# Experts of a routed feed-forward layer: four result tiles with a semaphore each in place of two

## The chip, the cores and the metric

The kernel runs on one core of one Trainium2 chip. The metric is the device time of one execution in microseconds (us).

## What is computed

Sixteen clips of 500 frames by 80 features go through a small audio tower. The input is stacked with five taps, multiplied by a 128 wide convolution, passed through ReLU and normalised over the batch; then comes a layer of attention with 8 heads, then a block whose own attention has 8 heads of 16, and then its experts, which this case is about:

```python
h = _layernorm(x + o, ln1_g, ln1_b)
t = h.reshape(b * s, d)                               # 7936 tokens x 128
probs = jax.nn.softmax(t @ gate_W + gate_b, axis=-1)
idx = jnp.argmax(probs, axis=-1)                      # one of 8 experts
gw = jnp.max(probs, axis=-1)
hid = jax.nn.gelu(jnp.einsum('nd,edf->enf', t, W1) + b1[:, None, :])     # 128 -> 512
out_all = jnp.einsum('enf,efd->end', hid, W2) + b2[:, None, :]           # 512 -> 128
out = out_all of the expert idx, times gw             # cut to its meaning
return h + out                                        # added to the tower's own h
```

Everything is float32. There are N = 16 x 496 = 7936 tokens.

## The kernel before

All but the last part of the program is convolution and the two attentions, in loops over the 16 clips. While they run, each token's row (its 128 features `t`, its 128 residual values, its gate value and its own number) is scattered into the DRAM tensor `routed`, one region for each expert. What follows is the stage of the experts. VectorE makes a `table` of 39 tiles (`MT`) of 256 tokens (`TR`), each of one expert. A tile is worked on in these steps, where i is the tile and k = i % 8 its slot in a ring of `AHEAD` = 8 slots:

- SyncE fetches the 256 rows (`fetch_rows`, L371, into `xr[k]`) and the expert's weights (`fetch_weights`, L367, into `we[k]`). The first 8 tiles are fetched at once. After that `refill` (from L383) waits until tile i - 8 has landed in DRAM and fetches tile i into its slot.
- TensorE runs, for each i, `up(i + 1)` (8 matmuls, L770), `turn_x(i + 2)` (two transposes, L762) and `down(i)` (16 matmuls, L779, into one of two PSUM banks `po`). `turn_x` waits for both transfers of its tile, and `up(i)` for VectorE's copy of the turned rows `xf`.
- ScalarE applies GELU between `up` and `down` (`hidden`, L977).
- VectorE runs, for each i, `keep_x(i + 2)` (the copy of the turned rows out of PSUM, L1376) and then `finish(i)`: it adds the bias to what `down(i)` made (L1382), multiplies by the gate value (L1385) and adds the residual (L1387). All three write the result tile `y`.
- GpSimd runs `store(i)`: two indirect DMAs (L1531) that scatter the tile's 256 rows from `y` to their places in `out`.

The order on each engine is as written, so an instruction that waits holds all behind it. There are two result tiles, `y[0]` and `y[1]`, and two semaphores that count their DMAs' landings, `d_out[0]` and `d_out[1]`. The function `stored` (from L323) is the wait for them; `finish` and `store` both call it, so VectorE does not write `y[i % 2]` before tile i - 2 has landed. `refill` waits on the same semaphores for tile i - 8. SyncE waits for all of them at the end.

```python
def stored(eng, k, p):
    if not isinstance(p, int) or p:
        eng.wait_ge(d_out[k % 2], p * 16 * TC)      # p earlier tiles have used this y
```

`by_tile` (L302) writes such a sequence as a hardware loop of 8 tiles at a time and hands each step the number p.

Of the kernel before, what the change touches and what calls it, by code (L numbers as in the profile page):

```python
# [12 lines left out]
ALU = mybir.AluOpType  # L13
# [6 lines left out]
B, T, FIN, D, TAPS = 16, 500, 80, 128, 5  # L20
# [10 lines left out]
N = B * S  # L31
TR, TC = 256, 2
MT = N // TR + NE
KT = -(-N // TR)
CAP = (KT + 1) * TR
PAY = 2 * D + 2
AHEAD = 8
NOBODY = 1 << 20
EPS = 1e-5
RSQRT_SEED = float(0x5F3759DF)  # L40
# [65 lines left out]
def tower(nc, xt, conv_w, att1_w, att2_w, rows_w, moe_w, pads, consts, routed, out):  # L106
    with ExitStack() as whole:
        def sem(name):
            return whole.enter_context(nc.semaphore(name))

        def sb(name, shape, dt=F32, ctx=whole):
            return ctx.enter_context(nc.sbuf_tensor(name, shape, dt))
# [106 lines left out]
        a3 = ExitStack()  # L219
        xr = [sb(f"xr{i}", [128, TC, PAY], ctx=a3) for i in range(AHEAD)]  # L220
        we = [sb(f"we{i}", [128, M_END], ctx=a3) for i in range(AHEAD)]
        xf = [sb(f"xf{i}", [128, TR], ctx=a3) for i in range(2)]
        hid = [sb(f"hid{i}", [128, NC, TR], ctx=a3) for i in range(2)]
        y = [sb(f"y{i}", [128, TC, D], ctx=a3) for i in range(2)]
        a3.close()


# [2 lines left out]
        px, py, po = ps[:, 4, :], ps[:, 5, :], [ps[:, 6, :], ps[:, 7, :]]  # L230
# [6 lines left out]
        def tiles(bank, w=D):  # L237
# [3 lines left out]
        d_x = [sem(f"d_x{i}") for i in range(4)]  # L241
        d_cw, d_cst, d_a1, d_a2, d_rows = (sem(n) for n in ("d_cw", "d_cst", "d_a1", "d_a2", "d_rows"))
        d_routed, d_pad, d_fill = sem("d_routed"), sem("d_pad"), sem("d_fill")
        d_out = [sem("d_out0"), sem("d_out1")]
        d_tile = [sem(f"d_tile{i}") for i in range(AHEAD)]
        dve_step = sem("dve_step")
        held = sem("held")
# [26 lines left out]
        xt_made, xt_kept, hid_made, gelu_done, y_moe_made, y_moe_used, y_done = (sem(n) for n in (  # L274
            "xt_made", "xt_kept", "hid_made", "gelu_done", "y_moe_made", "y_moe_used", "y_done"))
# [18 lines left out]
        def hold(eng):  # L294

            eng.sem_inc(held, 1)

        def arrived(i, k):

            return (i - k) * (32 // AHEAD) + 32  # L300

        def by_tile(eng, work, first=0, last=MT, step=None, per=0):  # L302


            rounds = last // AHEAD
            with eng.Fori(first // AHEAD, rounds) as r:
                if step:
                    step.loop(r - first // AHEAD, per * AHEAD)
                for k in range(AHEAD):
                    work(r * AHEAD + k, k, r * (AHEAD // 2) + k // 2)  # L310
                if step:
                    step.end(rounds - first // AHEAD)
            for k in range(last % AHEAD):
                work(rounds * AHEAD + k, k, rounds * (AHEAD // 2) + k // 2)

        def fill_regions(eng, experts):

            eng.wait_ge(counted, 1)
            for e in experts:
                end = eng.value_load(runs_i[0:1, e:e + 1], min_val=0, max_val=NE * CAP)  # L320
                eng.dma_start(routed[bass.ds(end, TR), :].rearrange("(p t) n -> p (t n)", t=TC), pad[:, :]).then_inc(d_fill, 16)

        def stored(eng, k, p):  # L323

            if not isinstance(p, int) or p:
                eng.wait_ge(d_out[k % 2], p * 16 * TC)

        def feat_b(b):
            return feat[:, bass.ds(b * S, S)]
# [9 lines left out]
        def groups_in(h, a, b):  # L339

            return [w // 3 for w, _, _, last in pieces(h)[a:b] if last and (w % 3 == 2 or w == SEG - 1)]
# [5 lines left out]
        @block.sync  # L347
        def _(sp):
            sp.dma_start(cw[:, :], conv_w).then_inc(d_cw, 16)
            for i in range(4):  # L350
                n = B * T // 4
                sp.dma_start(xin[:, i * n:(i + 1) * n], xt[:, i * n:(i + 1) * n]).then_inc(d_x[i], 16)
            sp.dma_start(cst[:, :], consts).then_inc(d_cst, 16)
            sp.dma_start(rows[:, :], rows_w).then_inc(d_rows, 16)
            sp.dma_start(raw, att1_w[:, 0:A_WLT]).then_inc(d_a1, 16)
            sp.dma_start(wlt[:, :, :].rearrange("p c n -> p (c n)"), att1_w[:, A_WLT:A_END]).then_inc(d_a1, 16)
            sp.dma_start(pad[:, :], pads).then_inc(d_pad, 16)
            sp.dma_start(w2a[:, :], att2_w).then_inc(d_a2, 16)

            sp.wait_ge(d_pad, 16)  # L360
            sp.dma_start(routed[NE * CAP:NE * CAP + TR, :].rearrange("(p t) n -> p (t n)", t=TC), pad[:, :]).then_inc(d_fill, 16)

            fill_regions(sp, range(NE // 2))

            def fetch_weights(i, k):
                whose_w = sp.value_load(table[0:1, 1, bass.ds(i, 1)], min_val=0, max_val=(NE - 1) * 128)
                sp.dma_start(we[k][:, :], moe_w[bass.ds(whose_w, 128), :]).then_inc(d_tile[k], 16)  # L367

            def fetch_rows(i, k):
                first = sp.value_load(table[0:1, 0, bass.ds(i, 1)], min_val=0, max_val=NE * CAP)  # L370
                sp.dma_start(xr[k][:, :, :].rearrange("p t n -> p (t n)"),  # L371
                             routed[bass.ds(first, TR), :].rearrange("(p t) n -> p (t n)", t=TC)).then_inc(d_tile[k], 16)


            sp.wait_ge(table_made, 1)
            sp.wait_ge(d_routed, 16 * NT * B)
            for i in range(AHEAD):
                fetch_weights(i, i)
                if i == 0:
                    sp.wait_ge(d_fill, 16 * (NE + 1))  # L380
                fetch_rows(i, i)

            def refill(i, k, p):  # L383

                sp.wait_ge(d_out[k % 2], (p - AHEAD // 2 + 1) * 16 * TC)
                fetch_rows(i, k)
                fetch_weights(i, k)

            by_tile(sp, refill, AHEAD)
            sp.wait_ge(d_out[0], (MT + 1) // 2 * 16 * TC)  # L390
            sp.wait_ge(d_out[1], MT // 2 * 16 * TC)

        @block.tensor
        def _(pe):
# [392 lines left out]
            def tile(i, k, p):  # L787
                up(i + 1, (k + 1) % AHEAD)
                turn_x(i + 2, (k + 2) % AHEAD)
                down(i, k)  # L790

            by_tile(pe, tile, last=MT - 2)
            up(MT - 1, (MT - 1) % AHEAD)
            down(MT - 2, (MT - 2) % AHEAD)
# [3 lines left out]
        def _(act):  # L798
# [173 lines left out]
            def hidden(i, k, p):  # L972

                act.wait_ge(y_moe_made, 2 + i - 1)
                for c in range(NC):
                    act.wait_ge(hid_made, i * NC + c + 1)
                    act.activation(hid[k % 2][:, c, :], sc[:, c, 0:TR], ACT.Gelu_apprx_tanh,  # L977
                                   bias=we[k][:, M_B1 + c:M_B1 + c + 1]).then_inc(gelu_done, 1)

            by_tile(act, hidden)  # L980

        @block.vector
        def _(dve):
# [5 lines left out]
            step = Steps(dve, dve_step)  # L989
# [384 lines left out]
            def keep_x(i, k):  # L1374
                dve.wait_ge(xt_made, i + 1)
                dve.tensor_copy(xf[k % 2][:, :], (px, py)[k % 2][:, 0:TR]).then_inc(xt_kept, 1)  # L1376

            def finish(i, k, p):
                dve.wait_ge(y_moe_made, 2 + i + 1)

                stored(dve, k, p)
                dve.tensor_tensor(y[k % 2][:, :, :], po[k % 2][:, 0:TC * D].rearrange("p (t n) -> p t n", t=TC),  # L1382
                                  we[k][:, M_B2:M_B2 + D].unsqueeze(1).broadcast_to([128, TC, D]), ALU.add).then_inc(y_moe_used, 1)
                dve.wait_ge(y_moe_used, 2 + i + 1)
                step.did(dve.tensor_tensor(y[k % 2][:, :, :], y[k % 2][:, :, :], xr[k][:, :, 2 * D:2 * D + 1].broadcast_to([128, TC, D]), ALU.mult))  # L1385
                step.wait()
                dve.tensor_tensor(y[k % 2][:, :, :], y[k % 2][:, :, :], xr[k][:, :, D:2 * D], ALU.add).then_inc(y_done, 1)  # L1387

            def tile(i, k, p):
                keep_x(i + 2, (k + 2) % AHEAD)  # L1390
                finish(i, k, p)
# [2 lines left out]
            keep_x(1, 1)  # L1394

            for k in range(AHEAD):
                tile(k, k, k // 2)
            by_tile(dve, tile, AHEAD, MT - 2, step, 1)
            for i in (MT - 2, MT - 1):
                finish(i, i % AHEAD, i // 2)  # L1400

        @block.gpsimd
        def _(pool):
            step = Steps(pool, pool_step)
# [120 lines left out]
            def store(i, k, p):  # L1525
                pool.wait_ge(y_done, i + 1)

                stored(pool, k, p)
                hold(pool)
                for t in range(TC):  # L1530
                    pool.indirect_dma_start(out_rows, bass.IndirectOffsetOnAxis(ap=xr[k][:, t, 2 * D + 1:2 * D + 2].bitcast(I32), axis=0),  # L1531
                                            y[k % 2][:, t, :], None, bounds_check=N - 1, oob_is_err=False).then_inc(d_out[k % 2], 16)

            for k in range(AHEAD):
                store(k, k, k // 2)
            by_tile(pool, store, AHEAD)


# [74 lines left out]
```

## Time and profile before

| | us |
|---|---|
| median of 3 runs | 2526.69 |
| lowest and highest of them | 2521.1 and 2529.13 |
| the profiled execution, its own time | 2524.14 |
| its span, from the first to the last instruction | 2522.3 |

The profiled execution is one of the same kernel, 2.55 us below the median. The page of the profile gives each engine's busy time and the chain of work that ended last. Waits say who waited for whom. The timeline lists instructions in order of time, merged where the same one repeats, with the idle time before it in brackets. PE is TensorE's matmuls, DVE is VectorE, ACT ScalarE, POOL GpSimd, and SPq the queue on which SyncE issues DMAs. The stage of the experts runs from about 2339 us to the end of the span.

### The profile page before, as it was taken

What the parts mean: (1) busy time and instruction counts of PE and PEld (TensorE: products, weight loads), DVE (VectorE), ACT (ScalarE), POOL (GpSimd) and SP (SyncE); (2) the same over time, 40 slices, a digit from 0 to 9 for tenths busy, and PEclk for the clock granted to TensorE, in tenths of its full rate; (3) what the DMA queues carried; (4) which work ended last, traced back from release to release, by engine and by line L of the source; (5) the groups of instructions that cost most, each with busy time, mean ns of one, the idle gap of its engine ahead of it and who ended that gap; (6) DMA issues with size and microseconds to landing.
All of it is one profiled execution on the core that took longest, in us unless ns stands there. A gap on an engine that the chain in (4) does not pass through costs nothing.

```text
span 2522.3 us, 41988 instructions
## 1 busy us (share of the span) xinstructions
PE 2351.8 (93%) x13937; PEld 1900.2 (75%) x13937; DVE 1545.8 (61%) x3081; ACT 1200.7 (48%) x1751; POOL 402.7 (16%) x602
## 2 busy tenths in 40 slices
PE   8689999999999999999999997999999999995797
PEld 3378988899889989988988895666666565663786
DVE  1565665565557555755575556778778678774333
ACT  2454444444445443544454434666566565562343
POOL 1000000000000000000000001133233233233344
PEclk9689999999999999999999998999999999997898
DMA  3000000000000000000000000000000000001774
GB/s 111 0 1 1 1 0 0 0 0 0 0 0 0 0 0 0 0 0 0 0 0 0 0 0 1 1 17 8 8 16 8 8 16 8 8 16 46 240 228 133
DMA packets 25717, 55.31 MB, mean 22 GB/s; under 512 B 10198, under 2 KB 10204, under 8 KB 25552
## 3 DMA queue, kind: packets, MB, share of 16 engines
q1 hardware_dynamic: 13392, 41.42, 5.3%
q0 software_dynamic: 11712, 12.37, 1.9%
q10 hardware_dynamic: 576, 1.06, 0.1%
q8 instruction: 20, 0.33, 0.1%
q14 instruction: 17, 0.14, 0.0%
HBM read 40.10 MB, written 15.68 MB: 22 GB/s over the span
## 4 chain that ended last, share of the span: by engine, by line
PE 70%; DVE 15%; issue 7%; DMA 4%; POOL 3%; ACT 1%; DVEq 1%; POOLq 0%; SPq 0%; ACTq 0%
PE ps L501 22%; PE ps L512 10%; DVE mx L1205 5%; PE ps L488 5%; PE ps L474 5%; PE ps L489 5%; PE ps L447 3%; DMA out<-y,xr 3%; PE ps L409 3%; PE ps L449 3%; PE ps L448 3%; PE ps L629 2%; PE ps L613 2%; PE ps L614 2%; PE ps L481 1%
## 5 line engine op out<-in xcount | busy, mean ns | idle before, releaser
L501 PE MATMUL ps<-val,prob 124*128 124x129 f32 x4864 | 606.0, 275 | 0.2 <-ACT prob L855 0.2
L501 PEld LDWEIGHTS ps<-val,prob 124*128 124x128 f32 x4864 | 591.9, 192 | 18.4 <-ACT prob L855 0.4
L1137 DVE TENSOR_REDUCE mx<-ps 124x2 f32<-124x992 f32 x256 | 292.9, 1186 | 141.8 <-PE ps L474 141.8
L855 ACT ACTIVATE prob<-ps 124x992 f32<-124x992 f32 x256 | 243.4, 998 | 250.2 <-PE ps L489 250.2
L1205 DVE TENSOR_REDUCE mx<-ps 124x2 f32<-124x992 f32 x258 | 294.2, 1180 | 3.7 <-PE ps L598 1.7
L1412 POOL MEMSET prob<- 124x64 f32 (+6 forms) x224 | 70.1, 313 | 1410.8 <-PE ps L481 1394.3
L914 ACT ACTIVATE prob<-ps 124x992 f32<-124x992 f32 x256 | 246.6, 993 | 75.8 <-PE ps L614 73.6
L512 PE MATMUL ps<-wlt,mixed 128*124 128x128 f32 x1024 | 240.7, 397 | 10.9 <-DVE mixed L1113 10.9
L512 PEld LDWEIGHTS ps<-wlt,mixed 128*124 128x124 f32 x1024 | 237.7, 328 | 13.9 <-DVE mixed L1113 13.9
L613 PE MATMUL ps<-qb,kb 128*124 128x496 f32 x512 | 211.1, 412 | 24.8 <-DVE mx L1205 15.7
L488 PE MATMUL ps<-xb,yb 68*124 68x496 f32 x512 | 210.1, 410 | 0.8 <-DVE xb L1118 0.8
L873 ACT COPY val<-ps 124x512 f32<-124x512 f32 x128 | 75.1, 587 | 268.9 <-PE ps L449 261.5
L489 PE MATMUL ps<-xa,ya 128*124 128x496 f32 x512 | 198.4, 387 | 0.0
L614 PE MATMUL ps<-qa,ka 128*124 128x496 f32 x512 | 198.0, 387 | 0.0
L613 PEld LDWEIGHTS ps<-qb,kb 128*124 128x124 f32 x512 | 94.4, 184 | 92.2 <-issue 39.3
L847 ACT CAST xa<-ps 64x496 fp32r<-64x496 f32 x129 | 73.0, 566 | 188.2 <-PE ps L449 188.2
L1127 DVE TENSOR_TENSOR toks<-toks,ps 124x512 f32 (+1 forms) x16 | 11.0, 688 | 243.9 <-PE ps L512 243.9
L1118 DVE TENSOR_TENSOR xb<-ps,cst 4x496 fp32r<-4x496 f32 x128 | 86.0, 672 | 115.7 <-PE ps L481 115.7
L598 PE MATMUL ps<-ka,qa 128*124 128x496 f32 x516 | 151.6, 416 | 2.4 <-DVE kb L1192 2.4
L474 PE MATMUL ps<-ya,xa 128*124 128x496 f32 x512 | 146.8, 409 | 3.2 <-DVE xa L1103 3.2
L1113 DVE TENSOR_TENSOR mixed<-ps,rden 128x384 f32<-128x384 f32 (+1 forms) x176 | 144.7, 822 | 6.1
L1118 DVE TENSOR_TENSOR qb<-ps,cst 4x496 fp32r<-4x496 f32 x128 | 85.8, 670 | 66.2 <-PE ps L603 41.9
(184 smaller groups left out, 3687.6 us busy)
## 6 DMA issues: line engine op xcount, KB each, us to landing
we<-in_moe_w SPq DMA_DIRECT2D x39, 578.0 KB, 4.8
xr<-routed SPq DMA_DIRECT2D x39, 258.0 KB, 4.1
toks<-in_xt SPq DMA_DIRECT2D x4, 750.0 KB, 9.5
routed<-pad SPq DMA_DIRECT2D x5, 258.0 KB, 4.1
out<-y,xr POOLq DMA_INDIRECT x78, 3.7
routed<-pad ACTq DMA_DIRECT2D x4, 258.0 KB, 4.3
mixed<-in_att_w SPq DMA_DIRECT2D x1, 1024.0 KB, 19.2
routed<-pay,place_i POOLq DMA_INDIRECT x64, 4.2
```

What stands on the lines that cost most here:

```text
L474: mm = pe.matmul(sc[0:R, t, 0:S], xa[k][:, t * R:(t + 1) * R], ya[k][:, :], start=True, stop=True)
L488: pe.matmul(sc[0:R, t, 0:S], yb[k][0:E1 + NT, tok], xb[k][0:E1 + NT, :], start=True, stop=False)
L489: mm = pe.matmul(sc[0:R, t, 0:S], ya[k][:, tok], xa[k][:, :], start=False, stop=True)
L501: mm = pe.matmul(bank[:, at:at + D + 1], prob[h % 2][:, t, col:col + 128], val[:, t, h, :], start=opens and t == 0, stop=closes and t == N ...
L512: mm = pe.matmul(tiles(py)[:, t, :], mixed[:, a:a + H1 * (R - 1) + 1:H1], wlt[:, c, :], start=c == 0, stop=c == H1 - 1)
L613: pe.matmul(dst, kb[g][:, tok], qb[j][:, :], start=True, stop=False)
L614: mm = pe.matmul(dst, ka[g][:, tok], qa[j][:, :], start=False, stop=True)
L855: act.activation(prob[h % 2][:, 2 * half:2 * half + 2, offset(h):offset(h) + S], sc[0:R, 2 * half:2 * half + 2, 0:S], ACT.Exp, scale=1.0 / ...
L914: act.activation(prob2[j][:, 2 * half:2 * half + 2, :], pair[PAIR[use + half]][0:R, :, 0:S], ACT.Exp, scale=float(E2) ** -0.5).then_inc(ex ...
L1118: dve.tensor_tensor(dst[rows_, :].rearrange("p (t n) -> p t n", t=NT), bank[rows_, 0:R].unsqueeze(1).broadcast_to([NT, NT, R]), cst[rows_, ...
L1137: dve.tensor_reduce(mx1[:, 64 + 2 * half:66 + 2 * half], sc[0:R, 2 * half:2 * half + 2, 0:S], AX.X, ALU.max).then_inc(max_done, 1)
L1205: dve.tensor_reduce(mx[:, 2 * half:2 * half + 2], pair[PAIR[use + half]][0:R, :, 0:S], AX.X, ALU.max).then_inc(max2_done, 1)
```

## The change

There are four result tiles and four semaphores, one for each. Every `k % 2` that chooses a `y` or a `d_out` becomes `k % YB`, and the number of earlier uses p is counted in fours instead of twos. `po`, `xf` and `hid` stay at two. Nothing is added or taken away among the matmuls, VectorE's operations or the DMAs. SyncE's last wait is on four semaphores.

```diff
+YB = 4
-        y = [sb(f"y{i}", [128, TC, D], ctx=a3) for i in range(2)]
+        y = [sb(f"y{i}", [128, TC, D], ctx=a3) for i in range(YB)]
-        d_out = [sem("d_out0"), sem("d_out1")]
+        d_out = [sem(f"d_out{i}") for i in range(YB)]
-                    work(r * AHEAD + k, k, r * (AHEAD // 2) + k // 2)
+                    work(r * AHEAD + k, k, r * (AHEAD // YB) + k // YB)
...
-                eng.wait_ge(d_out[k % 2], p * 16 * TC)
+                eng.wait_ge(d_out[k % YB], p * 16 * TC)
...
-                sp.wait_ge(d_out[k % 2], (p - AHEAD // 2 + 1) * 16 * TC)
+                sp.wait_ge(d_out[k % YB], (p - AHEAD // YB + 1) * 16 * TC)
...
-            sp.wait_ge(d_out[0], (MT + 1) // 2 * 16 * TC)
-            sp.wait_ge(d_out[1], MT // 2 * 16 * TC)
+            for i in range(YB):
+                sp.wait_ge(d_out[i], len(range(i, MT, YB)) * 16 * TC)
...
-                dve.tensor_tensor(y[k % 2][:, :, :], po[k % 2][:, 0:TC * D].rearrange("p (t n) -> p t n", t=TC),
+                dve.tensor_tensor(y[k % YB][:, :, :], po[k % 2][:, 0:TC * D].rearrange("p (t n) -> p t n", t=TC),
...
-                                            y[k % 2][:, t, :], None, bounds_check=N - 1, oob_is_err=False).then_inc(d_out[k % 2], 16)
+                                            y[k % YB][:, t, :], None, bounds_check=N - 1, oob_is_err=False).then_inc(d_out[k % YB], 16)
```

On VectorE, in the tiles 2 to 4 that stand ahead of the loop, the order before is this (the names after the operation are what it writes and reads, and in brackets stand the semaphores that it waits for):

```order
L1376 COPY xf0<-ps 128x256 [waits xt_made]
L1382 TENSOR_TENSOR y0<-ps,we2 128x256 [waits d_out0,y_moe_made]
L1385 TENSOR_TENSOR y0<-y0,xr2 128x256 [waits y_moe_used]
L1387 TENSOR_TENSOR y0<-y0,xr2 128x256 [waits dve_step]
L1376 COPY xf1<-ps 128x256 [waits xt_made]
L1382 TENSOR_TENSOR y1<-ps,we3 128x256 [waits d_out1,y_moe_made]
...
L1382 TENSOR_TENSOR y0<-ps,we4 128x256 [waits d_out0,y_moe_made]
```

and with the change, in the same tiles:

```order
L1377 COPY xf0<-ps 128x256 [waits xt_made]
L1383 TENSOR_TENSOR y2<-ps,we2 128x256 [waits y_moe_made]
L1386 TENSOR_TENSOR y2<-y2,xr2 128x256 [waits y_moe_used]
L1388 TENSOR_TENSOR y2<-y2,xr2 128x256 [waits dve_step]
L1377 COPY xf1<-ps 128x256 [waits xt_made]
L1383 TENSOR_TENSOR y3<-ps,we3 128x256 [waits y_moe_made]
...
L1383 TENSOR_TENSOR y0<-ps,we4 128x256 [waits d_out0,y_moe_made]
```

No instruction moved. The wait for a landing (`d_out0`, `d_out1`) is gone from tiles 2 and 3, and in tile 4 `d_out0` now counts tile 0 and no longer tile 2. All line numbers after L37 are one higher in the changed file.

## Rows read from the trace of the kernel before

**Rows 1.** The page: busy us (share) xinstructions, and the chain that ended last by engine

```profile
PE 2351.8 (93%) x13937; PEld 1900.2 (75%) x13937; DVE 1545.8 (61%) x3081; ACT 1200.7 (48%) x1751; POOL 402.7 (16%) x602
PE 70%; DVE 15%; issue 7%; DMA 4%; POOL 3%; ACT 1%; DVEq 1%; POOLq 0%; SPq 0%; ACTq 0%
```

**Rows 2.** Waits from 2344 to 2523 us: us in total, times, longest us

```profile
DVE y L1382 <- DMA out<-y,xr: 62.6, 19, 5.6
...
PE ps L762 <- DMA xr<-routed: 25.7, 1, 25.7
...
PE ps L770 <- DVE xf L1376: 12.5, 14, 2.3
```

**Rows 3.** Timeline of PE: start us, us, line and operation; tiles that ran without a pause

```profile
2353.99 1.89 PE L770 MATMUL ps<-xf,we 128*128 128x256 f32 x8
...
2357.73 1.89 PE L770 MATMUL ps<-xf,we 128*128 128x256 f32 x8
...
2376.40 1.89 PE L770 MATMUL ps<-xf,we 128*128 128x256 f32 x8
```

**Rows 4.** Timeline of PE: the first pause, the longest, and the last two `up`

```profile
2380.70 1.99 PE L770 MATMUL ps<-xf,we 128*128 128x256 f32 x8 [0.40 <-DVE xf L1376]
...
2491.73 3.26 PE L770 MATMUL ps<-xf,we 128*128 128x256 f32 x8 [2.31 <-DVE xf L1376]
...
2497.24 1.89 PE L770 MATMUL ps<-xf,we 128*128 128x256 f32 x8
...
2504.70 1.89 PE L770 MATMUL ps<-xf,we 128*128 128x256 f32 x8
```

**Rows 5.** Timeline of DVE, one pair of tiles (even, odd, next even)

```profile
2437.74 0.43 DVE L1382 TENSOR_TENSOR y<-ps,we 128x256 f32<-128x256 f32 x1 [4.15 <-DMA out<-y,xr]
...
2439.39 0.42 DVE L1382 TENSOR_TENSOR y<-ps,we 128x256 f32<-128x256 f32 x1
...
2446.47 0.42 DVE L1382 TENSOR_TENSOR y<-ps,we 128x256 f32<-128x256 f32 x1 [4.25 <-DMA out<-y,xr]
```

**Rows 6.** Timeline of POOL, the two stores of the even tile of that pair

```profile
2440.05 1.07 POOL L1531 DMA_INDIRECT out<-y,xr  x1 [3.80 <-DVE y L1387]
2441.43 0.97 POOL L1531 DMA_INDIRECT out<-y,xr  x1 [0.30 <-issue]
```

**Rows 7.** Stretches: us, busy by engine, granted PE clock, DMA share, GB/s

```profile
2356.00:2373.00 17.00, 17.00 (x123) 15.95 (x123) 7.26 (x18) 7.48 (x17) 8.31 (x9) 1.00 0.66 215
...
2375.00:2490.00 115.00, 105.34 (x716) 96.17 (x715) 42.70 (x106) 50.91 (x112) 53.50 (x54) 1.00 0.74 232
```

**Rows 8.** DMA from 2373 to 2475 us: queue, packets, MB, share of 16 engines

```profile
q1 hardware_dynamic: 6978, 20.70, 66.8%
q0 software_dynamic: 1536, 2.85, 7.3%
...
we<-in_moe_w SPq DMA_DIRECT2D x24, 578.0 KB, 5.0
```

**Rows 9.** Instructions of the tile we: DMA to landing

```profile
DMA to landing us min/median/max: 3.7/4.8/5.8
```

**Rows 10.** Timeline of SP's queue, the refill for tile 12, and of DVE, tile 6's landing wait

```profile
2379.61 0.34 SPq L371 DMA_DIRECT2D xr<-routed  x1
2381.13 0.34 SPq L367 DMA_DIRECT2D we<-in_moe_w  x1
...
2378.87 0.43 DVE L1382 TENSOR_TENSOR y<-ps,we 128x256 f32<-128x256 f32 x1 [3.63 <-DMA out<-y,xr]
```

**Rows 11.** Instructions of the tensor out: count, duration ns min/median/max

```profile
L1531 POOL DMA_INDIRECT out<-y,xr x78: 969/972/1161, 2356.4 to 2514.5; - x78
```

**Rows 12.** The tail: DVE's last `finish`, and POOL's last two stores

```profile
2510.62 0.42 DVE L1382 TENSOR_TENSOR y<-ps,we 128x256 f32<-128x256 f32 x1 [0.86 <-DMA out<-y,xr]
...
2513.21 0.97 POOL L1531 DMA_INDIRECT out<-y,xr  x1 [0.30 <-issue]
2514.49 0.97 POOL L1531 DMA_INDIRECT out<-y,xr  x1 [0.30 <-issue]
```

More of the change, by code:

```diff
@@ L313, in by_tile @@
             for k in range(last % AHEAD):
-                work(rounds * AHEAD + k, k, rounds * (AHEAD // 2) + k // 2)
+                work(rounds * AHEAD + k, k, rounds * (AHEAD // YB) + k // YB)
         def fill_regions(eng, experts):
@@ L1381, in finish @@
                 stored(dve, k, p)
-                dve.tensor_tensor(y[k % 2][:, :, :], po[k % 2][:, 0:TC * D].rearrange("p (t n) -> p t n", t=TC),
+                dve.tensor_tensor(y[k % YB][:, :, :], po[k % 2][:, 0:TC * D].rearrange("p (t n) -> p t n", t=TC),
                                   we[k][:, M_B2:M_B2 + D].unsqueeze(1).broadcast_to([128, TC, D]), ALU.add).then_inc(y_moe_used, 1)
                 dve.wait_ge(y_moe_used, 2 + i + 1)
-                step.did(dve.tensor_tensor(y[k % 2][:, :, :], y[k % 2][:, :, :], xr[k][:, :, 2 * D:2 * D + 1].broadcast_to([128, TC, D]), ALU.mult))
+                step.did(dve.tensor_tensor(y[k % YB][:, :, :], y[k % YB][:, :, :], xr[k][:, :, 2 * D:2 * D + 1].broadcast_to([128, TC, D]), ALU.mult))
                 step.wait()
-                dve.tensor_tensor(y[k % 2][:, :, :], y[k % 2][:, :, :], xr[k][:, :, D:2 * D], ALU.add).then_inc(y_done, 1)
+                dve.tensor_tensor(y[k % YB][:, :, :], y[k % YB][:, :, :], xr[k][:, :, D:2 * D], ALU.add).then_inc(y_done, 1)
             def tile(i, k, p):
@@ L1396, in _ @@
             for k in range(AHEAD):
-                tile(k, k, k // 2)
+                tile(k, k, k // YB)
             by_tile(dve, tile, AHEAD, MT - 2, step, 1)
             for i in (MT - 2, MT - 1):
-                finish(i, i % AHEAD, i // 2)
+                finish(i, i % AHEAD, i // YB)
         @block.gpsimd
@@ L1531, in store @@
                     pool.indirect_dma_start(out_rows, bass.IndirectOffsetOnAxis(ap=xr[k][:, t, 2 * D + 1:2 * D + 2].bitcast(I32), axis=0),
-                                            y[k % 2][:, t, :], None, bounds_check=N - 1, oob_is_err=False).then_inc(d_out[k % 2], 16)
+                                            y[k % YB][:, t, :], None, bounds_check=N - 1, oob_is_err=False).then_inc(d_out[k % YB], 16)
             for k in range(AHEAD):
-                store(k, k, k // 2)
+                store(k, k, k // YB)
             by_tile(pool, store, AHEAD)
```

## The prediction

> **What bounds the kernel now.** I read the page first. TensorE is busy for 93% of the span and carries 70% of the chain that ended last; the DMAs and VectorE carry 4% and 15% [rows 1]. A change of buffers in one stage can only be worth what TensorE waits for there, so everything before 2344 us stays as it is: the change touches none of it.
>
> In the waits of the stage of the experts [rows 2] the reader sees two things. VectorE waited 62.6 us, 19 times, for the landing of a result tile. TensorE waited 12.5 us in 14 pieces for VectorE's copy `xf`, and once, at the start, for a fetch. So the fetches are never late after the first, and TensorE's pauses come through VectorE. The path is: `finish(i)` holds VectorE until tile i - 2 has landed; behind it in VectorE's order stands `keep_x(i + 3)`, whose copy `up(i + 3)` needs.
>
> The timeline of TensorE gives the two paces. From 2353.99 to 2376.40 there are six tiles without a pause: (2376.40 - 2353.99) / 6 = **3.735 us a tile** [rows 3]. From 2353.99 to the last `up` at 2504.70 there are 36 tile steps in 150.71 us, 4.19 a tile [rows 3, 4]. Twelve of the pauses lie in between, the first 0.40 us, the longest 2.31.
>
> Why VectorE waits can be added up on one even tile. `finish` starts at 2437.74; POOL's first store starts 2.31 later (2440.05), its second 1.38 after that (2441.43), and the next even tile's `finish` is released at 2446.47, 5.04 after the second [rows 5, 6]. The loop is 8.73 us, against 2 x 3.735 = 7.47 for two tiles of TensorE. Two buffers miss by 1.26 us a pair.
>
> **The change part by part.**
>
> *Four result tiles.* The same loop of 8.73 us now has 4 x 3.735 = 14.94 us. It fits with 6.2 us to spare, so VectorE's landing wait should end almost everywhere, and so should the pauses of TensorE. What is late next? VectorE has four operations of some 0.43 us a tile, 1.7 us. POOL issues two stores, each 0.97 us and 0.30 before it [rows 6], 2.5 us a tile. Both are under 3.735, so TensorE's own pace is next, and it is a floor: the matmuls are the same. The sum:
>
> - 36 steps x 3.735 = 134.5 us in place of 150.7: **-16.3 us**. Of this, some 11.4 us are the idle times themselves (12.5 less the 1.1 of the first two tiles, which stay). The rest is the restart behind each pause and a lower clock after the longest: the `up` at 2491.73 takes 3.26 us where others take 1.89, and the step to 2497.24 is 5.51 us, 1.8 over pace [rows 4]. The granted clock is 1.00 (the level of 2.4 GHz) in the stretches ahead of it, the one without a pause included [rows 7], so I let it stay there.
>
> *The tail.* VectorE's last `finish` waited 0.86 us for a landing; that wait ends. But POOL issues the last four stores back to back, the last two at 2513.21 and 2514.49 [rows 12], and these follow from tile 37's result, not from the wait. **0**, bounds -0.9 (the whole wait) and 0.
>
> *Waits and registers.* `refill`, `finish` and `store` each wait as often as before, on other semaphores. SyncE's final wait names four instead of two, all but one of them long passed. I cost this at nothing; no row has a price for two more passed semaphores, and one POOL gap of 0.30 us [rows 6] is the nearest upper bound. On the other side nothing excludes a gain of the same size, since the program has two rows fewer on SyncE, VectorE and POOL.
>
> *Refills come sooner.* They are released by the same landings, which now come at TensorE's pace. With unpaused TensorE, tile 4's `down` ends when `up(6)` starts, 2353.99 + 4 x 3.735 = 2368.93. Landed 0.2 + 8.73 later, 2377.86. The profile issues the rows 0.74 and the weights 2.26 us after the release at 2378.87 [rows 10], so the weights go out at 2380.12 and land within 3.7 to 5.8 us [rows 9], at the latest 2385.9. They are needed behind `up(11)`, which starts at 2387.61 and takes 1.89: 2389.5. Spare: 3.6 us, so **0**. This is the thinnest cover in the argument.
>
> *DMA load.* From 2373 to 2475 us the engines were busy (66.8 + 7.3)% of 102 us, for 24 tiles: 3.15 us a tile [rows 8]. At 3.735 a tile this is 84%, up from 74% [rows 7]. It fits, with 0.6 us.
>
> A rule stands against the price of the landing. The rows give 5.04 us from the start of the second store to the release. The Trainium skill, DMA: Bandwidth & Descriptors, section Anatomy of one DMA — SWDGE (gpsimd) path, fits a transfer issued from GpSimd as about 2.0 us + bytes / 436e3. By it, the 64 KB of one store make an estimated 2.15 us, the loop would be 2.31 + 1.38 + 0.97 + 2.15 = 6.8 us, under 7.47, and there would be no wait to remove: 2524. The trace disagrees (62.6 us of such waits), and I go by the trace.
>
> Sum: 2524.14 - 16.3 = 2507.8 us for the profiled execution. That execution was 2.55 us below the median of the runs, and from the median the sum is 2510.4. Between the two I take **2509 us**.
>
> **The rivals.**
>
> 1. *The gain is partly given back to late transfers.* For: DMA share rises to 84% and stores share the engines with fetches; the longest fetch took 5.8 us against a spare of 3.6. Against: no fetch but the first was late, in tiles without a pause too [rows 2, 3]. If each step were set by a DMA cost of 3.95 us in place of 3.15, the 36 steps would take 142.2 us: -8.5, **2516 to 2518**.
> 2. *Nothing changes.* The loop through the landing is not the bound, or DMA work a tile is really 4.1 us and takes the wait's place. For: 62.6 us of VectorE's wait are worth only 12.5 on TensorE. Against: rows 5 and 6 close the loop to the tenth. **2521 to 2529**. Here too stands the rule of the fit above, and that the build keeps two counters; its order names `d_out0` to `d_out3`, which speaks against that.
> 3. *Slower: the ring of eight slots becomes the bound.* A slot is used again after: `down` ends, 0.2 + 8.73 to land, 0.74 + 1.52 to issue, 5.8 to land, 17.0 in all, and three steps less 1.89 from `turn_x` to the end of its `down`, 9.3: 26.3 us, against 8 x 3.735 = 29.9. It decides from 3.6 us more. Eight stores could be in flight where four were, and land later among fetches. The stage is slower than before when the 28 steps of refilled tiles exceed (150.7 - 29.9) / 28 = 4.31 us, so when those 17.0 us grow to 5 x 4.31 + 1.89 = 23.5. With both landings doubled (27.8 us) a step is 5.2 and the time **2548**. Against: only some 8.9 / 3.735, between two and three, tiles are in flight at once, hardly more than now.
> 4. *Slower: VectorE holds up POOL's stores.* A POOL store with VectorE at work beside it took 1161 ns at most, 972 in the median [rows 11]. Two of the longest with their gaps are 2.9 us a tile, under 3.735, so by the rows nothing comes of it. The Trainium skill, SBUF — State Buffer, section Who interferes with whom, says that an instruction of VectorE in a two-port mode blocks GpSimd's descriptor writing for its whole length; the page tells of a DMA of some 620 ns that takes 3100. By that factor of five an estimate is 10.3 us a tile and over 200 us more. VectorE was busy 42.7 of 115 us in this stage already [rows 7], and no store shows it.
>
> **How the numbers follow.** About 0.3%, 7.6 us, is what a measurement of this kernel can tell from no change. My forecast has 0.85; rival 1 has 0.08 (a quarter of it within 0.3%, where little is left of the gain), rival 2 0.04, rivals 3 and 4 together 0.03. The forecast's own range is 2509 with the 2.6 us between execution and median on the low side, its floor 2504, and up to 2515 when some pauses remain. With rival 1 the range that should hold it 8 times in 10 is **2503 to 2518**. Faster 0.89 (0.85 less 0.02 for pauses that stay, plus 0.06), the same 0.08, slower 0.03.
>
> **What would show it.** In the changed profile: VectorE's wait for `out` under 3 us; TensorE's wait for `xf` near 1.1 us, from the first two tiles alone; starts of `up` 3.73 us apart from first to last; granted clock 1.00 until the tail; DMA share about 0.83 in the stage; POOL's last store about 2498. Waits of TensorE at L763 for a fetch would show rival 1 or 3, by their size. A `finish` that still waits for `out` would show landings over 14 us, and my loop wrong. A pause of TensorE without either would mean a bound that I have not seen.

## The result and the profile after

| | before | with the change |
|---|---|---|
| median of 5 runs each, us | 2523.66 | 2511.05 |
| lowest and highest | 2521.1 and 2529.13 | 2507.67 and 2513.66 |
| the profiled execution, its own time | 2524.14 | 2513.48 |
| its span | 2522.3 | 2511.6 |

The ratio is 0.9947, with a 95% interval of 0.9931 to 0.9964: 13.4 us less, between 9.1 and 17.4. The kernel is faster, by somewhat less than the 16.3 us of the sum. The median, 2511.05, is 2 us above the forecast of 2509.

The page's chain that ended last, by engine, answers to [rows 1]:

```profile
PE 75%; DVE 13%; issue 6%; POOL 3%; ACT 1%; DMA 1%; DVEq 1%; POOLq 0%; ACTq 0%; SPq 0%
```

TensorE's share rose by five points, and that of the DMAs fell from 4% to 1%. The waits of the stage of the experts, the lines that answer to [rows 2]:

```profile
DVE y L1383 <- PE ps L780: 53.7, 39, 2.2
...
PE ps L763 <- DMA xr<-routed: 25.9, 1, 25.9
...
PE ps L771 <- DVE xf L1377: 1.1, 2, 0.6
```

VectorE waits for TensorE in all 39 tiles, and for a landing in none. TensorE's wait for `xf` is 1.1 us, that of the first two tiles. The timeline of TensorE, from the first transposes to the last `up` (start us, us, line and operation):

```profile
2347.81 0.69 PE L763 MATMUL ps<-cst,xr 128*128 128x128 f32 x2 [25.93 <-DMA xr<-routed]
2349.01 3.78 PE L771 MATMUL ps<-xf,we 128*128 128x256 f32 x8 [0.52 <-DVE xf L1377]
...
2353.83 3.78 PE L771 MATMUL ps<-xf,we 128*128 128x256 f32 x8 [0.61 <-DVE xf L1377]
...
2359.61 1.89 PE L771 MATMUL ps<-xf,we 128*128 128x256 f32 x8
...
2494.04 1.89 PE L771 MATMUL ps<-xf,we 128*128 128x256 f32 x8
```

From 2359.61 to 2494.04 are 36 steps in 134.43 us, 3.734 each, where the profile before has 150.71 [rows 3, 4]. That is the whole -16.3 us. But the span fell by 10.7 only, and the rows say where the other 5.6 us are. The first transposes start at 2347.81 in place of 2344.62, 3.2 us later, and from them to 2359.61 it takes 11.8 us in place of 9.4. There the second `up` took 3.78 us as the first did; in the timeline before, it took 1.99. The stretches tell why (us, busy by engine, granted clock, DMA share, GB/s); the first line is of the kernel before, the others are of the changed one:

```profile
2350.00:2355.00 5.00, 4.84 (x31) 4.48 (x32) 1.21 (x4) 2.14 (x5) 0.00 (x0) 1.00 1.03 400
...
2350.00:2355.00 5.00, 4.39 (x12) 3.14 (x11) 0.42 (x1) 1.90 (x4) 0.00 (x0) 0.50 1.01 382
...
2373.00:2475.00 102.00, 102.00 (x715) 95.12 (x714) 46.24 (x109) 51.17 (x112) 53.43 (x55) 1.00 0.85 259
```

After the idle time of 25.9 us TensorE begins at a granted clock of 0.50, the level of 1.2 GHz, and it stayed there for both first tiles in this execution. The idle time did not bring it down: it stood at 0.50 from 2300 us on, while TensorE still worked. Then it holds 1.00. Both 3.2 and 2.4 us lie ahead of any instruction whose order or wait differs, and 3.0 of the 3.2 are there before the stage begins: the first of POOL's last four sends of routed rows starts at 2324.12 in place of 2321.12. What follows the last `up` takes 17.6 us in both.

### The profile page after: what moved, and what is told of

It is laid out like the page before. It is cut to its first block, busy times and chain, and to the rows that moved or that the text cites. A ratio compares the mean times of both kernels' runs of the same rounds, so it can differ in the third digit from the quotient of the medians.

```text
span 2511.6 us, 41975 instructions
## 1 busy us (share of the span) xinstructions
PE 2350.9 (94%) x13937; PEld 1901.0 (76%) x13937; DVE 1548.2 (62%) x3081; ACT 1201.0 (48%) x1751; POOL 402.2 (16%) x602
## 4 chain that ended last, share of the span: by engine, by line
PE 75%; DVE 13%; issue 6%; POOL 3%; ACT 1%; DMA 1%; DVEq 1%; POOLq 0%; ACTq 0%; SPq 0%
PE ps L502 22%; PE ps L513 10%; DVE mx L1206 5%; PE ps L489 5%; PE ps L490 5%; PE ps L475 5%; PE ps L448 3%; PE ps L771 3%; PE ps L410 3%; PE ps L780 3%; PE ps L450 3%; PE ps L449 3%; PE ps L630 2%; PE ps L614 2%; PE ps L615 2%
## 5 line engine op out<-in xcount | busy, mean ns | idle before, releaser
L513 PEld LDWEIGHTS ps<-wlt,mixed 128*124 128x124 f32 x1024 | 237.7, 328 | 13.9 <-DVE mixed L1114 13.9
```

Source lines behind the costliest of these rows:

```text
L513: mm = pe.matmul(tiles(py)[:, t, :], mixed[:, a:a + H1 * (R - 1) + 1:H1], wlt[:, c, :], start=c == 0, stop=c == H1 - 1)
```

## Experiments

Twelve profiles of eleven kernels. Two of these are copies, one of the kernel with the change and one, profiled twice, of the kernel before. Of each profile I took the same three numbers: the start of the first transposes, the 36 steps from the third `up` to the last, and the waits.

**The changed kernel once more.** No edit.

> The changed kernel once more, as it is. Two accounts of why its median came out 12.6 us under the one before while the stage's 36 steps became 16.3 us shorter. Chance: the start of the stage (first transpose at 2347.8 us against 2344.6, and two slow first tiles) differs from execution to execution; then this profile's first transpose lies anywhere from 2343 to 2349, the steps are 134.4 us again, and the ratio to the kernel before is 0.9935 (-16.3 us), within 0.992 to 0.996. Systematic: the change itself delays the start; then the first transpose is at 2347 to 2349 again, the first two tiles are slow again, and the ratio is 0.9958 (-10.7 us).

Ratio 0.9947 (0.9928 to 0.9966). First transposes at 2345.20, 12.1 us from there to the third `up`, 36 steps in 134.43 us. The steps repeat exactly; the start does not. Neither account was met whole: the first transposes came 2.6 us sooner, as chance allows, but the two slow first tiles came again.

**Which wait it was.** Two kernels put one wait of the old kind back into the changed one:

```diff
+        def stored_two(eng, k, p):
+            n = p + 1 if k % YB >= 2 else p
+            if not isinstance(p, int) or n:
+                eng.wait_ge(d_out[(k - 2) % YB], n * 16 * TC)
...
-                stored(dve, k, p)                  # first kernel: VectorE
+                stored_two(dve, k, p)
...
-                stored(pool, k, p)                 # second kernel: POOL
+                stored_two(pool, k, p)
```

> The changed kernel, but VectorE waits for tile i - 2 in place of i - 4 before it writes a result tile; POOL and the refills wait as in the changed kernel. If the whole gain comes from VectorE's wait for a landing: 36 steps back at 150 to 151 us, TensorE waiting some 12 us for xf, and the time of the kernel before (ratio 0.998 to 1.002). If something else of the change (new addresses, four counters, the refills' or POOL's waits) makes the gain: steps of 3.735 us and ratio near 0.995.

> The changed kernel, but POOL waits for tile i - 2 before it stores tile i, VectorE for i - 4. Theory: POOL's own loop is 1.3 + some 5 us from store to landing, 6.4 us, under the 7.47 us of two tiles, so nothing waits: steps 134.4 us, ratio as of the changed kernel, 0.993 to 0.996. Rival (it is POOL's wait that paced the kernel before, and VectorE only followed): steps near 150 us and ratio 0.998 to 1.002.

With VectorE waiting for tile i - 2 the gain is gone: ratio 1.0005 (0.9991 to 1.0019), 36 steps in 145.3 us. With POOL waiting for it the gain stays: 0.9941 (0.9919 to 0.9964), 134.43 us, although POOL did wait for a landing once, 1.5 us. Waits in the first of the two (in total, times, longest):

```profile
DVE y L1389 <- DMA out<-y,xr: 46.5, 14, 4.8
...
PE ps L777 <- DVE xf L1383: 9.7, 11, 1.6
```

It is VectorE's wait alone, and neither the four addresses nor the counters. The steps were somewhat shorter than the 150 to 151 us that I had expected, and no account had foreseen that; more below.

**Is it the order on VectorE?** The kernel before, with the copy `xf` on ScalarE and not in front of `finish`:

```diff
+            def keep_x(i, k):                      # in the part of ScalarE; VectorE's is gone
+                act.wait_ge(xt_made, i + 1)
...
+                act.copy(xf[k % 2][:, :], (px, py)[k % 2][:, 0:TR]).then_inc(xt_kept, 1)
...
+                hidden(i, k, p)
+                keep_x(i + 1, (k + 1) % AHEAD)
```

> The kernel before, two result tiles, but the copy xf is made by ScalarE, so that VectorE's wait for a landing no longer stands ahead of it. Theory (the loop through two result tiles sets the rate, 8.4 to 8.7 us for two tiles, whatever the copy waits for): TensorE waits somewhere else, before down for y_moe_used, the 36 steps stay at 145 to 152 us, ratio 0.996 to 1.003. Rival (VectorE's order is at fault: the wait harms only because the copy is queued behind it): steps 134 to 138 us and ratio near 0.995.

Ratio 1.0003 (0.9988 to 1.0018), 36 steps in 147.4 us. The end after the last `up` was 20.9 us in place of 17.6, so the whole time says less here than the steps. The waits:

```profile
DVE y L1389 <- DMA out<-y,xr: 101.2, 25, 6.7
...
PE ps L779 <- DVE y L1389: 11.3, 10, 1.6
```

TensorE's 11.3 us now stand before `down` (L779), for the PSUM bank that `finish` empties. The loop through two result tiles sets the rate, and the instruction at which TensorE meets it does not matter. The path over `xf` that I described is true of the trace before, but the gain does not depend on it.

**The loop, shortened.** The kernel before with the first of two stores alone; half of the output rows are not written.

```diff
-                eng.wait_ge(d_out[k % 2], p * 16 * TC)
+                eng.wait_ge(d_out[k % 2], p * 16)      # so too in the waits of SyncE
...
-                for t in range(TC):
+                for t in range(1):
                     pool.indirect_dma_start(out_rows, ...
```

> The kernel before, two result tiles, but only the first of each tile's two stores is issued (half of the output rows are not written). The loop loses the 1.38 us between the stores: 8.73 - 1.38 = 7.35 us, just under 7.47. Theory (loop against two steps of TensorE): nearly all pauses go, 36 steps take 134.5 to 138 us, and the tail is 1.3 to 2.6 us shorter: ratio 0.992 to 0.995. Rival (it is the load on the DMA engines that paces the stage: 128 KB of 1 MB a tile is stored, and half of it is gone): a step goes from 4.19 by 6% at most to 3.93, 36 steps take over 141 us, ratio 0.996 to 0.998.

Ratio 0.9926 (0.991 to 0.9943), and 36 steps in 134.43 us with two result tiles. VectorE waited for no landing:

```profile
DVE y L1382 <- PE ps L779: 54.2, 39, 2.2
```

A shorter loop ends every pause. The DMA load fell as well, by 64 KB a tile, but the rate did not stop at the 3.93 us that a share of 6% would give. The loop came down by more than the 1.38 us, so the 7.35 us were not what this kernel had. From `finish` to the fetch of the rows that its landing released it took 6.9 us in the mean of the 30 tiles from the second refill on; less about 0.8 from release to fetch (0.70 to 0.98 for the even tiles of the kernel before, in its three profiles), the landing came some 6.1 us after `finish`, an estimate. A store landed 3.2 us after its issue in the median, where it took 3.5 to 3.9 in the three profiles of the kernel before.

The end after the last `up` was 12.4 us in place of 17.6, 5.2 less, where 1.3 to 2.6 were expected. Of this, 2.0 us are POOL's last store, which starts 7.8 us after the last `up` in place of 9.8. The other 3.2 lie behind its start: from there to the end it takes 4.6 us in place of 7.8, and what makes that difference stays open.

**The ring of eight slots.** The prediction called the spare of the fetches its thinnest cover, 3.6 us. Two kernels let a refill wait for tile i - 7 and i - 6:

```diff
-                sp.wait_ge(d_out[k % YB], (p - AHEAD // YB + 1) * 16 * TC)
+                sp.wait_ge(d_out[(k - 7) % YB], (p - (k % YB < 3)) * 16 * TC)
...
+                sp.wait_ge(d_out[(k - 6) % YB], (p - (k % YB < 2)) * 16 * TC)
```

> The changed kernel, but a refill for tile i waits until tile i - 7 has landed and not i - 8, so each fetch goes out 3.735 us later. The prediction's spare for fetches was 3.6 us at the longest landing and 4.6 at the median. If that is right: the fetches are just in time, TensorE waits for them 0 to 5 us in all in the stage behind the first, 36 steps take 134.5 to 139 us, ratio 0.993 to 0.997. If the spare is larger than I think (over 5 us): no wait at all, 134.4 us. If it is nearly used up already: waits from the first refill on, steps over 4 us, ratio over 0.998.

> The same, but a refill waits for tile i - 6: 7.47 us later than in the changed kernel. By the prediction's sum for the ring, 5 steps less 1.89 us plus 17.0 us of latency for 8 slots becomes 17.0 - 1.89 = 3 steps for 6 slots: 5.0 us a step at the longest landing of fetches, 4.7 at the median (16.0 us). 30 refilled steps then cost 29 to 38 us over 3.735: 36 steps take 163 to 172 us, TensorE waits for xr or we, ratio to the kernel before 1.005 to 1.009. If the ring had much more spare than 3.6 us: under 150 us and ratio under 1.0.

With seven slots in use: ratio 0.9949 (0.9933 to 0.9966), 134.43 us, and no wait for a fetch after the first, as expected for a spare of over 5 us and not for one of 3.6. With six: 1.0013 (1.0003 to 1.0023), 36 steps in 148.78 us, and this row of waits:

```profile
PE ps L763 <- DMA we<-in_moe_w: 8.9, 15, 2.8
```

The mechanism is there: late fetches make TensorE wait and take back the whole gain. But I had expected 163 to 172 us, so my sum for the ring's latency was too long. An estimate from 148.78: less six steps of 3.735 there are 126.4 us for 30 steps, 4.21 each, and 6 x 4.21 - (3 x 4.21 - 1.89) = 14.5 us of latency in place of 17.0. (The granted clock also fell once behind the longest of these waits, 0.66 from 2427 to 2432 us, so a little of the 148.78 is not the ring's.) With eight slots the spare is then 5 x 3.735 + 1.89 - 14.5 = 6.1 us, which agrees with seven slots still being free of waits. The timeline of the changed kernel has the pieces, here for tile 22 and the refill of its slot, from VectorE, POOL and SyncE's queue:

```profile
2441.96 0.43 DVE L1383 TENSOR_TENSOR y<-ps,we 128x256 f32<-128x256 f32 x1 [1.36 <-PE ps L780]
...
2444.21 0.97 POOL L1532 DMA_INDIRECT out<-y,xr  x1 [1.49 <-DVE y L1388]
...
2445.49 0.97 POOL L1532 DMA_INDIRECT out<-y,xr  x1 [0.31 <-issue]
...
2449.75 0.33 SPq L372 DMA_DIRECT2D xr<-routed  x1
...
2450.92 0.33 SPq L368 DMA_DIRECT2D we<-in_moe_w  x1
```

From `finish` to the fetch of the rows there are 7.8 us here, and 7.6 to 9.4 over the 30 tiles from the second refill on, in the mean 8.2, where I had put 8.73 + 0.74. The weights go out 1.17 us after the rows, where I had 1.52, and land in 4.8 us in the median, where I took the longest, 5.8. The 1.52 and the 5.8 were the longest there are. The 8.73 was of one pair of the kernel before, and it is not a fixed price: there the loops that ended in a wait took 5.7 to 10.05 us, 8.3 in the mean. In the changed kernel and its copy, whose stores go out evenly, the fetches come 8.2 and 8.7 us after `finish` in the mean, so the landings come some 7.4 and 7.9 us after it (less 0.8, an estimate). Whether the pairs of stores close behind each other in the kernel before make its loop longer, no run shows.

**Eight result tiles.** `YB = 8`.

> The changed kernel with eight result tiles and eight semaphores. Theory (four tiles already cover the loop of 8.7 us with 14.9): nothing more, 36 steps of 134.4 us, ratio as of the changed kernel, 0.993 to 0.996. Rival (pauses that a single profile did not show come from landings over 14 us in other executions): up to 3 us faster than the changed kernel. Its first transpose is one more sample of where the stage starts.

Ratio 0.9944 (0.9927 to 0.9961), 134.43 us. Four were enough.

**The kernel before, twice more.** No edit.

> The kernel before once more, for its profile. The runs gave a gain of 12.6 to 15 us where its one profile said 16.3. If the pauses of the kernel before differ from execution to execution, this profile's 36 steps take less than 150.7 us: 145 to 150 us, as in the two kernels with the wait for tile i - 2 put back or kept (145.3 and 147.4). If the pauses are always the same: 150.5 to 151 us, and the difference lies in the start of the stage alone.

> The same kernel a third time, one more sample: 36 steps within 145 to 151 us, first transpose within 2342 to 2349 us, and 9.3 to 12.2 us from there to the third up.

The first copy has a ratio of 1.0002 (0.999 to 1.0013). 36 steps in 147.71 and 146.46 us, against 150.71 in the first profile. First transposes at 2348.77 and 2342.46. The longest pause of the first copy is like that of the profile before, but the clock did not fall after it. Timeline of TensorE in that copy, the longest pause and the `up` behind it:

```profile
2494.61 1.99 PE L770 MATMUL ps<-xf,we 128*128 128x256 f32 x8 [2.24 <-DVE xf L1376]
...
2498.44 1.89 PE L770 MATMUL ps<-xf,we 128*128 128x256 f32 x8
```

The same `up` took 3.26 us in the profile before, after a pause of 2.31 [rows 4]; the granted clock was 0.83 from 2489 to 2499 us there and 1.00 from 2489 to 2502 in the copy. The second copy's own time was 2518.2 us, a single one.

**Looking for more at the stage's start.** TensorE idles 24.5 to 25.9 us before the first transposes in every profile so far. Two kernels on top of the change: the first eight tiles' weights fetched ahead of the wait for the last routed rows, and then also the eight fills of the regions' ends put behind that wait.

```diff
-            sp.wait_ge(d_routed, 16 * NT * B)
             for i in range(AHEAD):
                 fetch_weights(i, i)
-                if i == 0:
-                    sp.wait_ge(d_fill, 16 * (NE + 1))
+            sp.wait_ge(d_routed, 16 * NT * B)      # second kernel: fill_regions(sp, ...) in its place
+            sp.wait_ge(d_fill, 16 * (NE + 1))
+            for i in range(AHEAD):
                 fetch_rows(i, i)
...
+            eng.wait_ge(d_routed, 16 * NT * B)     # second kernel, in fill_regions
```

> The changed kernel, but the first eight tiles' weights are fetched as soon as the table is made, ahead of the wait for the last routed rows. Theory (a fetch of the rows then goes out 1.1 us sooner and finds no weights before it): first transpose 1 to 2 us sooner after the last send, ratio as of the changed kernel less 0.0005. Rival (4.6 MB of weights, some 13 us of all DMA engines, hold up the last two sends, which already stand 7.7 us behind the fills): first transpose 0 to 6 us later, ratio up to 0.002 worse.

> The same, and the eight fills of the regions' ends are issued only when all routed rows have landed. In the kernels so far POOL pauses 7.7 us between the second and third of its last four sends, while the fills are moved. If the fills cause that pause: the four sends follow each other at 0.3 us unless the weights take the fills' place, the rows land some 8 us sooner, the fills take 6 us after them, and the first transpose comes 0 to 3 us sooner. If the pause has another cause (the weights cause it as well, or it is POOL's own): it stays at 7 us or more and the first transpose comes 5 us later.

Neither beats the change: 0.9958 (0.9942 to 0.9974), not told apart from it, and 0.9987 (0.9976 to 0.9999). From the first of POOL's last four sends to the first transposes it takes 23.7 us in the changed kernel (2324.12 to 2347.81) and 22.3 to 23.6 in the eleven other profiles with this start, 24.7 in the first of these (2324.39 to 2349.08) and 32.7 in the second (2323.38 to 2356.05). So, by one profile each, weights ahead of the sends cost 1 us or more, and fills behind the weights some 9, where 0 to 3 us less or 5 more were expected. POOL and SyncE in the second:

```profile
2328.74 8.29 SPq L367 DMA_DIRECT2D we<-in_moe_w  x8
2330.50 1.32 POOL L1486 DMA_INDIRECT routed<-pay,place_i  x1 [4.14 <-issue]
...
2341.90 4.80 SPq L323 DMA_DIRECT2D routed<-pad  x4
```

POOL's pause between its second and third send fell from 7.7 to 4.1 us without fills beside it, so the fills make a part of it; with weights and fills both beside it, in the first of the two kernels, it was 8.35 us. What makes the other 4.1 us stays open: the weights went out at 2328.74, when POOL had paused for 2.4 of the 4.1 us, so they are at most a part of it.

## Why the prediction was right, and what was mis-sized

- *The loop of two result tiles against two steps of TensorE.* Shown, from three sides: putting VectorE's wait back takes the gain away, shortening the loop by one store gives the full pace with two tiles, and moving the copy elsewhere gives nothing. The size of the loop was less sure than its closing sum looked: a shortfall of 1.26 us a pair would be 22.7 us over 18 pairs, and the steps lost 16.3. The pair that was added up was slower than the mean, 8.37 us a pair (150.71 / 18).
- *TensorE's pace as the floor.* Shown: 134.43 us for 36 steps in all seven profiles of kernels that compute everything and have VectorE free of the wait (134.44 in one of them), with six slots as the one exception.
- *The tail at 0.* Right: 17.60 us before and 17.56 after, from the last `up` to the end.
- *What is next.* Right as named: no landing wait, `xf` 1.1 us, clock 1.00, DMA share 0.85 where 0.83 to 0.84 was forecast. POOL's last store was to start at about 2498; it started at 2503.83, of which 5.6 us are the later start. No store of POOL took over 1007 ns with VectorE beside it, so nothing of rival 4 showed.
- *The size.* The term "36 steps x 3.735 = 134.5 us in place of 150.7" was mis-sized in its second number. I took one execution's pauses for the kernel's. Three profiles of the same kernel give 150.71, 147.71 and 146.46 us, in the mean 148.3, so the gain of the steps is 13.9 us, and the interval of the ratio has 13.4 at its centre. Some 1.8 us of the first profile's were a fall of the clock that its copies did not have.
- *The base.* That 2509 came within 2 us of the measured median owes something to luck. It rests half on a median of 2526.69 from three runs, 2.55 above the profiled execution; with two more runs the median was 2523.66, 0.5 below it. From that base the sum of 16.3 us gives 2507.4, 3.7 us under the measured median.
- *From one execution to the median.* The first transposes start between 2342.5 and 2348.8 us in all profiles but the two with a changed start, with and without the change, and the third `up` follows 9.3 to 12.2 us later. A difference of two spans carries both; the difference of the steps does not. One thing stays open here: the five profiles in which it took 11.7 us or more are all of kernels with four result tiles, against four other profiles of kernels with four or eight and all five with two, which took 9.3 to 9.9. Nothing that the change does stands ahead of that place, and five of nine against none of five may be chance. The start sorts the 14 profiles better: the five are exactly those whose first transposes start between 2345.20 and 2347.81 us, while the nine others start by 2344.62 or from 2348.44 on, whatever the number of tiles. This was seen afterwards, and no run was made to decide it. Between the first two profiles the two slow tiles are worth 2.4 us.
- *The spare of the fetches.* The step was costed at nothing, rightly, but with 3.6 us of cover where the runs give an estimate of 6.1. Rival 3's threshold was therefore set too low, and its 28 steps of refilled tiles leave three out: tiles 8 to 38 are 31. Rival 1 did not occur: at 85% DMA share no fetch was late.
- *The rule on the landing.* The rule of the Trainium skill (DMA: Bandwidth & Descriptors, Anatomy of one DMA — SWDGE (gpsimd) path) would have had the loop under 7.47 us and nothing to gain. The runs go against that, as the trace before did: with both stores in place, the median from a store's issue to its landing is 3.3 to 4.2 us in the profiles that give it, not 2.15, and with VectorE's wait put back the 36 steps took 145.3 us in place of 134.43.

## What to carry to other kernels

Add up the loop through a buffer (write, issue, landing, release) and compare it with the time in which the slowest engine goes through that many tiles: here 8.73 us in one pair, 8.3 in the mean, against 7.47, and about 1 us more or less decided some 14 us. The loop has to be read from several tiles, since it took 5.7 to 10.05 us from tile to tile. More buffers than the loop needs bring nothing, and it does not help to move the instruction that waits out of the way of others while the loop stays. Before a difference of profiles is called a gain, take the stretch that the change touches from two or three executions of the old kernel, since pauses that hang on DMA landings differ from run to run by several us.

## What the runs showed of the hardware

- In every profile the granted clock had gone to 0.50 between 2298 and 2309 us, before TensorE's idle time of 24.5 us or more began (at 2318 us or later), and it stood there still when the first transposes started. The return to 1.00 came 4.2 to 5.9 us after the first transposes in nine profiles, during the first `up` or the short gap behind it, and 9.8 to 10.8 us after them in five. The third `up` began 9.3 to 9.9 us after the first transposes in the nine and 11.7 to 12.2 in the five.
- The fetches that the landings released came late and early in turn from tile to tile although the tiles' stores were issued evenly, 3.73 us apart: in the changed kernel those of tiles 19 to 24 went out 9.1, 7.7, 9.2, 7.8, 9.4 and 7.9 us after the tile's `finish`.
- Eight fills of 258 KB moving beside POOL's indirect sends held the third send up for 7.1 to 8.4 us in every kernel whose fills were in their place. With the fills behind the sends, and weights in flight for the last 1.8 us of it, it was still held up for 4.1 us.
